# Features dealt to chunks with stride 8, weights in 4 KB pieces, free banks for the first turns, and the second sequence's last row blocks spread

### What is the reference?

```python
xn = layernorm(x)                                  # without scale or shift
q, k, v = xn @ w_q, xn @ w_k, xn @ w_v             # 1024 -> 128, one head
h = softmax(q @ k.T / sqrt(128)) @ v * head_dim_mask
s = h @ w_o                                        # 128 -> 1024
w = clip(round(kernel / scale), -8, 7) * scale     # scale = max|kernel| / 7
g = silu(xn @ w + bias + (xn @ a) @ b)             # 1024 -> 1024, rank 16
y = x + s * g
```

### What was edited?

Feature number p*8+c, and no longer c*128+p, goes to partition p of chunk c, for the rows and for all weights alike; the rows are therefore read with a stride of 8 elements where they are turned or split, and each partition of a wide weight load gets 4 KB in one piece. The first turns use PSUM banks 0, 2 and 6 and then 0 and 2 in turn. Blocks 25 to 31 are normalized one by one in the first seven items of SECOND, where before 25 to 27 were done in the last steps of the first attention and 28 to 31 in the first four items; blocks 23 and 24 and their statistics are moved behind the gates. The low-rank weights are made at S0 and not at V5 on GpSimd. The output sum of block 30 goes from GpSimd to VectorE. The core of the diff:

```diff
+    def features(t):
+        return t.rearrange("q (p c) -> q c p", c=NKC)
+    def chunks(t):
+        return t.rearrange("q (c p) -> q c p", c=NKC)
+    def turn_bank(T):
+        return (0, 2, 6)[T] if T < 3 else 2 * ((T + 1) % 2)
 # sync program
         def load_kern(c):
-            e.dma_start(kst[c][:, :], kern_hbm[cols(c, 128), :]).then_inc(d_kern[c], 16)
+            e.dma_start(kst[c][:, :],
+                        kern_hbm.rearrange("(p c) n -> c p n", c=NKC)[c]).then_inc(d_kern[c], 16)
         def load_wide(dst, hbm, done):
-            e.dma_start(dst.rearrange("p (c n) -> p c n", c=NKC),
-                        hbm.rearrange("(c p) n -> p c n", p=128)).then_inc(done, 16)
+            e.dma_start(dst[:, :], hbm.rearrange("(p c) n -> p (c n)", c=NKC)).then_inc(done, 16)
                 if s == 0 and t == 13:
-                    for U in range(25, 29):
-                        load_rows(U)
+                    load_rows(25)
                 elif s == 0 and t == 14:
-                    for U in (23, 24):
-                        turn_rows(U)
-                        load_rows(U + 6)
+                    load_rows(26)
+                    turn_rows(23)
+                    load_rows(27)
                 elif s == 0 and t == 15:
-                    for U in (25, 26, 27):
-                        turn_rows(U)
-                    load_rows(31)
+                    turn_rows(24)
+                    load_rows(28)
...
-            if i < 4:
-                turn_rows(28 + i)
+            if i == 0:
+                load_rows(29)
+                load_rows(30)
+            elif i == 1:
+                load_rows(31)
+            if i < 7:
+                turn_rows(25 + i)
 # tensor program
         def keep_busy(n):
             for _ in range(n):
-                e.matmul(bank(7, 128), identf[:, :], identf[:, :], start=True, stop=True)
+                e.matmul(bank(5, 128), identf[:, :], identf[:, :], start=True, stop=True)
         def turn_rows(T):
...
-            if T >= 2:
+            if T in (3, 4):
+                e.wait_ge(v_xl, T - 2)
+            elif T >= 5:
                 e.wait_ge(v_xl, T - 1)
             for c in range(8):
-                mm = e.matmul(PS[:, (T % 2) * 1024 + c * 128:(T % 2) * 1024 + (c + 1) * 128],
-                              rb[norm_buf(T)][:, cols(c, 128)], identf[:, :],
+                mm = e.matmul(PS[:, turn_bank(T) * 512 + c * 128:turn_bank(T) * 512 + (c + 1) * 128],
+                              features(rb[norm_buf(T)])[:, c, :], identf[:, :],
                               start=c % 4 == 0, stop=c % 4 == 3, is_transpose=True)
 # vector program, low_rows for T >= NPE
-                e.tensor_tensor(xlr[part_buf(T)][:, :], rb[norm_buf(T)][:, :], xhr[part_buf(T)][:, :],
+                e.tensor_tensor(chunks(xlr[part_buf(T)]), features(rb[norm_buf(T)]), chunks(xhr[part_buf(T)]),
                                 Alu.subtract).then_inc(v_xr, 1)
 # vector program, attention
+                if T == NT - 1:
+                    output(T - 1)
...
-                elif s == 0 and t == 13:
-                    low_rows(23)
-                    statistics(24)
                 if 0 < t < NB - 1:
                     gate(T + 1, 0)
-                if s == 0 and t == 13:
-                    low_rows(24)
-                elif s == 0 and t == 14:
-                    statistics(26)
-                    low_rows(25)
+                if s == 0 and t in (13, 14):
+                    low_rows(10 + t)
                 if t < NB - 1:
                     gate(T + 1, 1)
-                if s == 0 and t == 13:
-                    statistics(25)
-                elif s == 0 and t == 14:
-                    statistics(27)
-                    low_rows(26)
-                    statistics(28)
-                    low_rows(27)
+                if s == 0 and t in (13, 14):
+                    statistics(11 + t)
 # vector program, SECOND
-            if i == 0:
-                statistics(29)
-                low_rows(28)
-            elif i < 3:
-                statistics(29 + i)
-                low_rows(28 + i)
-            elif i == 3:
-                low_rows(31)
+            if i < 7:
+                if i < 6:
+                    statistics(26 + i)
+                low_rows(25 + i)
 # scalar program, normalize
-                e.activation(xhr[part_buf(T)][:, :], rb[k][:, :], Act.Identity, bias=nmr[:, T:T + 1],
+                e.activation(chunks(xhr[part_buf(T)]), features(rb[k]), Act.Identity, bias=nmr[:, T:T + 1],
                              scale=rstd[:, T:T + 1]).then_inc(a_xr, 1)
             done = a_xn if T < NPE else a_xf
-            e.activation(rb[k][:, :], rb[k][:, :], Act.Identity, bias=nmr[:, T:T + 1],
+            row = rb[k][:, :] if T < NPE else features(rb[k])
+            e.activation(row, row, Act.Identity, bias=nmr[:, T:T + 1],
                          scale=rstd[:, T:T + 1]).then_inc(done, 1)
 # scalar program, SECOND
-            if i < 4:
-                normalize(28 + i)
+            if i < 7:
+                normalize(25 + i)
```

More of the change, by code:

```diff
@@ L375, in sync_program @@
             kind, n = kind_and_number(item)
-            if i < 4:
-                turn_rows(28 + i)
[L378 to L383, removed]
+            if i == 0:
[5 more added lines that the diff above has]
+                turn_rows(25 + i)
+            if i in (3, 5, 7):
+                turn_low_rank(i // 2 + 7)
+            if i in (4, 6):
+                load_residual(14 + i // 2)
+            if kind == "V" and 11 <= n < 15:
                 turn_low_rank(n)
@@ L389, in sync_program @@
         attention(1)
-        e.wait_ge(g_out, NT - 1)
+        e.wait_ge(v_out, 1)
         e.dma_start(y_hbm[rows(NT - 2), :], rb[2][:, :]).then_inc(d_end, 16)
         for n in range(2):
-            e.wait_ge(v_out, n + 1)
+            e.wait_ge(v_out, n + 2)
             e.dma_start(y_hbm[rows(NT - 1), cols(n, 512)],
@@ L634, in low_rows @@
                 e.wait_ge(a_xh, T + 1)
-                e.tensor_tensor(xTl[:, cols(slot, D)], PS[:, cols(T % 2, 1024)],
+                e.tensor_tensor(xTl[:, cols(slot, D)], PS[:, turn_bank(T) * 512:turn_bank(T) * 512 + 1024],
                                 xTh[:, cols(slot, D)], Alu.subtract).then_inc(v_xl, 1)
@@ L741, in gated_output, with output @@
                                    Alu.mult, Alu.mult).then_inc(v_sg, 1)
+        def output(T):
+            k = res_buf(T)
+            e.wait_ge(d_row[k], 16 * res_loads[T])
+            e.wait_ge(v_sg, 2 * T + 2)
+            e.tensor_tensor(rb[k][:, :], rb[k][:, :], rb[4 + T % 2][:, :],
+                            Alu.add).then_inc(v_out, 1)
         def last_output(T, n):
@@ L803, in vector_program @@
         normalize(2)
+        low_rows(0)
         normalize(3)
@@ L807, in vector_program @@
             if kind == "t":
-                low_rows(n)
+                if n > 0:
+                    low_rows(n)
                 if n == 3:
@@ L822, in vector_program @@
                 v_total(n)
-                if n == 4:
-                    low_rows(14)
                 if n < 4:
@@ L830, in vector_program @@
                     e.tensor_reduce(kmaxc[:, :], km8[:, :], AX.X, Alu.max).then_inc(v_kmax, 1)
+                    low_rows(14)
                 elif n == 5:
@@ L908, in high_rows @@
             e.wait_ge(p_turn, T + 1)
-            e.copy(xTh[:, cols(T, D)], PS[:, cols(T % 2, 1024)]).then_inc(a_xh, 1)
+            e.copy(xTh[:, cols(T, D)],
+                   PS[:, turn_bank(T) * 512:turn_bank(T) * 512 + 1024]).then_inc(a_xh, 1)
         def q_high(g):
@@ L977, in attention @@
                     normalize(16 + t // 2)
-                elif s == 0 and t == 13:
-                    normalize(23)
                 if 0 < t < NB - 2:
@@ L982, in attention @@
                 if s == 0 and t == 13:
-                    normalize(24)
-                elif s == 0 and t == 14:
-                    normalize(25)
+                    normalize(23)
                 if t < NB - 1:
@@ L988, in attention @@
                 if s == 0 and t == 14:
-                    normalize(26)
-                    normalize(27)
+                    normalize(24)
         e.wait_ge(v_const, 1)
@@ L1092, in finish @@
                             Alu.add).then_inc(g_out, 1)
-            if T < NT - 2:
-                e.wait_ge(g_out, T + 1)
-                e.dma_start(y_hbm[rows(T), :], rb[k][:, :]).then_inc(d_y[T % 2], 16)
+            e.wait_ge(g_out, T + 1)
+            e.dma_start(y_hbm[rows(T), :], rb[k][:, :]).then_inc(d_y[T % 2], 16)
         def attention(s):
@@ L1099, in attention @@
                 T = NB * s + t
-                if t > 0:
+                if 0 < t and T < NT - 1:
                     finish(T - 1)
@@ L1103, in attention @@
                     inverse_std(17 + t // 2)
[L1104 to L1110, removed]
+                elif s == 0 and t in (13, 14):
```

(13 more changed lines are left out.)

### What did one profiled run look like?

The page is one execution under the profiler, slowest core; times in us unless marked ns, Lnnn a source line. Parts: engine busy times, 40 slices in busy tenths (PEclk is TensorE's granted clock), DMA queues, the critical chain, the costliest instruction groups (busy, mean ns, idle before and its releaser), DMA issues.

```text
span 631.0 us, 10581 instructions; the slowest of 8 cores (627.6 to 631.0 us)
## 1 busy us (share of the span) xinstructions
PE 603.7 (96%) x3507; PEld 342.3 (54%) x3507; DVE 390.7 (62%) x569; ACT 271.6 (43%) x369; POOL 183.3 (29%) x261
## 2 busy tenths in 40 slices
PE   7899989999999999999878999999999999999995
PEld 7666645555464554546344666555545556464652
DVE  4789897877667665756458511576654745465424
ACT  3357514556543554644425511455443335344310
POOL 3654370333133232312235512101111312111131
PEclk9799999999999999999988999999999999999998
DMA  8956918687998989789998730366658566575822
GB/s 235 298 164 201 189 27 204 108 131 201 211 192 193 188 211 183 175 191 194 266 225 193 139 97 10 71 108 131 162 129 190 114 174 167 134 162 124 194 110 112
DMA packets 199688, 102.67 MB, mean 163 GB/s; under 512 B 182946, under 2 KB 186018, under 8 KB 199636
## 3 DMA queue, kind: packets, MB, share of 16 engines
q1 hardware_dynamic: 195316, 86.27, 64.3%
q0 software_dynamic: 4320, 15.73, 6.2%
HBM read 40.12 MB, written 16.78 MB: 90 GB/s over the span
## 4 chain that ended last, share of the span: by engine, by line
PE 76%; DVE 10%; issue 5%; ACT 3%; DMA 3%; SPq 2%; POOL 1%; DVEq 0%; ACTq 0%; POOLq 0%
PE PS L523 15%; PE PS L522 15%; PE PS L541 4%; PE PS L542 4%; PE PS L543 4%; PE PS L502 4%; PE PS L504 4%; PE PS L503 4%; PE PS L481 4%; PE PS L434 3%; PE PS L439 3%; PE PS L436 3%; DMA rb<-x 3%; PE PS L526 2%; PE PS L560 2%
## 5 line engine op out<-in xcount | busy, mean ns | idle before, releaser
L522 PE MATMUL PS<-qk,xTh 128*128 128x512 bf16 x512 | 194.0, 379 | 2.1 <-DVE rb L733 2.1
L523 PE MATMUL PS<-qk,xTl 128*128 128x512 bf16 x512 | 194.0, 379 | 0.0
L1091 POOL TENSOR_TENSOR rb<-rb 128x1024 f32<-128x1024 f32 x31 | 72.5, 2340 | 270.4 <-DVE rb L740 270.3
L946 ACT ACTIVATE Af<-PS,nm 128x1024 f32<-128x1024 f32 x64 | 71.4, 1115 | 156.0 <-DVE nm L707 156.0
L716 DVE TENSOR_TENSOR Al<-Af,Ah 128x1024 bf16<-128x1024 f32 x64 | 78.4, 1226 | 93.0 <-ACT Ah L948 87.2
L522 PEld LDWEIGHTS PS<-qk,xTh 128*128 128x128 bf16 x512 | 50.1, 98 | 61.1 <-issue 2.6
L523 PEld LDWEIGHTS PS<-qk,xTl 128*128 128x128 bf16 x512 | 50.1, 98 | 58.5
L961 ACT ACTIVATE rb<-PS,scal 128x512 f32<-128x512 f32 x64 | 43.9, 693 | 87.5 <-PE PS L526 68.7
L704 DVE TENSOR_REDUCE mx<-PS 128x1 f32<-128x1024 f32 x64 | 75.4, 1216 | 1.0 <-PE PS L504 0.7
L733 DVE SCALAR_TENSOR_TENSOR rb<-rb,PS 128x512 f32<-128x512 f32 x64 | 42.7, 685 | 52.6 <-ACT rb L961 52.5
L541 PE MATMUL PS<-ATh,Vh 128*128 128x256 bf16 x256 | 70.5, 275 | 4.7 <-DVE rb L740 4.7
(11 more groups left out here) (110 smaller groups left out, 791.0 us busy)
## 6 DMA issues: line engine op xcount, KB each, us to landing
rb<-x SPq DMA_DIRECT2D x59, 512.0 KB, 4.8
y<-rb POOLq DMA_DIRECT2D x30, 512.0 KB, 3.7
kst<-kern SPq DMA_DIRECT2D x8, 512.0 KB, 7.4
rx<-x SPq DMA_DIRECT2D x5, 512.0 KB, 8.6
wk_st<-wk SPq DMA_DIRECT2D x1, 512.0 KB, 12.4
wv_st<-wv SPq DMA_DIRECT2D x1, 512.0 KB, 13.4
wq_st<-wq SPq DMA_DIRECT2D x1, 512.0 KB, 7.2
rb<-wo SPq DMA_DIRECT2D x1, 512.0 KB, 4.5
```

What stands on the lines that cost most here:

```text
L522: e.matmul(bank(4 + n), xTh4[:, slot, c, :], q, start=c == 0, stop=False)
L523: e.matmul(bank(4 + n), xTl4[:, slot, c, :], q, start=False, stop=False)
L1091: e.tensor_tensor(rb[k][:, :], rb[k][:, :], rb[4 + T % 2][:, :], Alu.add).then_inc(g_out, 1)
```

### How fast was the old version?

| what | value |
| --- | --- |
| median of 3 runs | 634.08 us (631.63 to 634.82) |
| the profiled execution | 632.75 us, span of its slowest core 631.0 us |
| TensorE matmul busy | 603.7 us (96%), 3507 instructions |
| VectorE / ScalarE / GpSimd busy | 390.7 / 271.6 / 183.3 us |
| one normalizing pass on ScalarE, 128x1024 f32 (L904) | 1240 ns, 25 of them |
| one turn of 128x128 on TensorE (L424) | 273 ns median, its weight load 141 ns, 96 of them |
| loads of wk, wv, wq, 512 KB each | 12.4, 13.4, 7.2 us from issue to landing |

### What was predicted before the run?

TensorE was taken as the bound, busy 603.7 of 631.0 us. Gains of about 10 us in its idle and slow-clock stretches gave 634 - 10 = 624, plus 1 us for strided reads: 625 us, range 616 to 635.

### What happened to the run time?

New time over old: 1.0227, so slower.

The kernel after takes 648.13 us (median, 646.96 to 650.78), the kernel before 634.31 us beside it: a ratio of 1.0227 with a 95% interval of 1.0205 to 1.0249, so 14 us slower.

What follows compares the result with a forecast made beforehand.

Steps and rivals of the forecast that it cites:

- I take 1 us back for strided reads.: In row reads at stride 8: their extra cost was put at 1 us, taken off the expected gain.
- The other terms: Gains expected at the start, between the two sequences and at the kernel's end: in sum about 10 us.
- The count behind it: Second projection: seven products of 3 to 5 us TensorE each set against about 3.2 us VectorE and ScalarE work per block.
- The end of the start: First turns and weights: a free bank ends a 4.8 us wait, larger pieces bring weights earlier; 3 us counted.
- The seam: Between the two sequences: earlier gates and moved blocks win 6 of 8.4 us waiting, plus 1 us of clock.
- The end: Last output: a sum on VectorE replaces one on GpSimd that slowed VectorE's last additions; 0 to 1 us won.
- The way to the other side: Half-pace strided reads: ScalarE passes 5.0 not 2.5 us per block, seven products wait 1.5 us each; 641 us; slower 0.13.
- The part on the turns: TensorE's 96 turns of row blocks were said to stretch too under stride 8; no size given.

### Why was the prediction wrong?

The prediction was 625 us, 9 us faster; the measured time is 648.13 us, 14 us slower. The main cause is the stride of 8 in the passes that normalize and split a row block on ScalarE and VectorE: with only those reads (and the turns') made contiguous, and all else as changed, the kernel took 619.87 us, 28.3 us less (27 us, if the 1.3 us are taken off by which the kernel before was slower beside the changed one); with the stride and the weight pieces put alone into the kernel before, it took 657.98 us against 632.98.

- **The step that failed: "I take 1 us back for strided reads."** No row stood behind this term, and it measured 27 to 28 us. The other terms were of the right size together: without the stride the change won 13.1 us where they count 10. A ScalarE pass over 128x1024 grew from 1.24 to 2.24 us, twice for each of 20 blocks, and VectorE's low part from 1.23 to 2.01 us. With the stride on ScalarE alone the kernel took 637.08 us, on VectorE alone 628.09 us, on neither 619.87 us, so about 60% of it are ScalarE's and 30% VectorE's; the rest comes with both together.
- **The count behind it: 3.2 us of VectorE and ScalarE work per block against 3 to 5 us of TensorE.** This compared busy times, engine by engine, at contiguous prices. In the second projection the block's work is a chain through three engines (statistics on VectorE, three small operations on GpSimd, two passes on ScalarE, the low part on VectorE), and VectorE, in order, takes the next V product only behind it. With the stride a round of two products and two blocks took 11.5 us, against 8.1 us of TensorE; with contiguous rows 8.1 us. Even the count of busy times turns over at the strided price: ScalarE alone was busy for 9.4 us of a round, and then waited 2.1 us for GpSimd. The second projection lost 11.6 us after its first V product, of which 8.1 us are waits for VectorE in three V products and most of the rest the products behind two of those waits: one took 4.3 and one 4.6 us instead of 3.1.
- **What the sum had nowhere: the clock behind the new waits.** TensorE had stood idle for 3.0 and 3.2 us ahead of these two products, and the mean granted clock was 0.58 from 364 to 368 us and 0.66 from 387 to 392, so part of that time ran at the lower level of 1.2 GHz. Three more products behind waits were as slow (mean granted clock 0.57 from 77 to 81 us, 0.61 from 156 to 160, 0.57 from 343 to 347). Together the five took some 8 us longer than with contiguous rows, where the clock stood at 1.00 in all five places; so nearly 30% of the stride's price came through the clock.
- **The end of the start, 3 us won.** With contiguous rows the first scores came 3.0 us earlier than before, just this, but partly by luck. The first K product was 5.9 us early, and 2.9 us of it were given back, most of them at the first V product. The prediction held the gain down because row loads fill the DMA engines; TensorE waited there (2.1 us) for VectorE's split of w_v, which came behind two normalizing passes on ScalarE, some 6 us after w_v had landed. With the stride the first scores came 3.0 us later than before, so it cost 6 us here: against contiguous rows, longer passes on both engines delayed the maximum of the kernel, for which TensorE waits, by 4.4 us (2.8 with ScalarE alone strided, 1.6 with VectorE alone), and the V product behind it took 1.7 us longer, at the lower clock. The larger weight pieces brought no clear gain: w_k landed in 10.8 us instead of 12.4, w_v in 14.1 instead of 13.4, w_q in 11.1 instead of 7.2.
- **The seam, 7 us won.** Right in kind: moving the statistics behind the gates and three blocks into the second projection took the hole. With contiguous rows the first K product of the second sequence came 10.5 us earlier than before, 8 of them won between the last output product ahead of the hole and there, and 2.7 more came by the first scores. In the changed kernel 5.8 us were won between those two products; 1.7 of them are clock: the product behind the hole took 5.2 us instead of 6.8, with a mean granted clock of 1.00 from 323 to 328 us, against 0.66 from 320 to 325 before.
- **A loss that wasn't foreseen: the third step of the first attention, 4.5 us.** In the steps before it the low part of a block stood ahead of a gate, two gated outputs and the row maxima on VectorE, and waited 2.8 us for ScalarE's two strided passes instead of 0.8 us; 1.7 of the 4.5 us are the slower clock behind that. The kernel with contiguous rows loses nothing there.
- **The end, 0 to 1 us won.** It was 0.2 us: the last output product starts 14.7 us later than before and the span is 14.5 us longer.
- **The way to the other side was the right one.** It named the strided passes at half pace (5.0 us for a block's two passes, measured 4.5), waits of 1.5 us in each of the seven products (measured 1.9 to 3.2 us in three of them), and 641 us; it left out the start, the attention and the clock. The price of a pass was nearly right; "slower" had a chance of 0.13 and no row to weigh it by, since no pass of the kernel before reads with such a stride. The part on the turns was wrong: they took 274 ns against 273.

The Trainium skill says of this, in "Advanced Engine Details and Errata", section "Memory Cachelines", that SBUF is read in lines of 16 bytes and that accesses which each fall in another line are penalized. At 8 float32 elements, 32 bytes, every read here falls in another line, and the trace agrees in kind, with 2.24 against 1.24 us on ScalarE; that section gives no size.

### What carries over to other kernels?

A layout that makes a few loads nicer is paid for by every pass that reads rows across it: price each such pass by a measured strided one before the loads' gain is counted, and if there is none, treat its price as the main risk. Where a block's work is a chain through several engines that run in order, add up the chain with its waits and set that against the bottleneck's time, not each engine's busy time. Count a wait of the bottleneck engine with what follows it: here a V product behind a wait of about 3 us took 1.2 to 1.7 us longer, at the lower clock. A change made of several parts can hide a gain: without the stride and the weight pieces the rest of this one took 622.33 us, 1.7% faster than before.

### What did the runs show of the hardware?

- Reading float32 with a stride of 32 bytes cost ScalarE 1.8 times the time (2.24 against 1.24 us) and VectorE 1.6 times (2.01 against 1.23 us). It made no difference to ScalarE's time whether the output was strided as well (2.24 us in place) or written in one piece (2.25 us), so the strided read alone is enough. The Trainium skill's "VectorE: DVE Perf Modes", section "Mode 1× (REGULAR) — the baseline", names odd strides among what works in that mode of one result per cycle, and gives no price for them; in this trace they cost VectorE 0.78 us in each low part, and the measurement decides.
- TensorE's transposing weight load of float32 took 191 ns with that stride and 141 ns without, and as it ran beside the product of 273 ns before it, the turns took hardly longer (274 ns).
- An operation of GpSimd on 128 numbers that takes 0.23 to 0.27 us took 1.43 to 1.91 us when it began early in VectorE's strided low part of 2.01 us, and 0.73 to 1.25 us beside contiguous ones of 1.23 us. Each time it ended within 0.15 us of the end of the low part; one that had begun before the low part kept its usual time. That the two compete for a path to memory is argued from these times only.
